# Eight batches woven node by node in the slots of a 17-tap convolution, with PSUM written in pairs 512 bytes apart

**Trace summary.** How to read it: one execution, slowest core, us unless ns; L and a number is a source line. 1 busy time by engine, 2 the same in 40 slices (tenths; PEclk the granted TensorE clock), 3 DMA queues, 4 the chain that set the end, 5 groups by cost and what they waited for, 6 DMA issues and landing times.

```text
span 293.6 us, 5038 instructions
## 1 busy us (share of the span) xinstructions
PE 285.9 (97%) x1500; PEld 238.1 (81%) x1500; DVE 246.2 (84%) x690; ACT 200.6 (68%) x464; POOL 45.0 (15%) x79
## 2 busy tenths in 40 slices
PE   8999999999999999999999999999999999999991
PEld 6787788888887888888888889988888798888881
DVE  2799899889989988659999998749998997835795
ACT  2889655688884769478784769568884867724444
POOL 3000004301103060001101151001100334000113
PEclk9999999999999999999999999999999999999999
DMA  7502450461013232722213031542201041330002
GB/s 246 229 0 75 144 188 28 124 227 52 29 37 109 71 101 82 214 107 71 71 36 107 11 132 71 190 167 71 71 36 36 0 143 71 88 126 0 12 26 107
DMA packets 12256, 27.23 MB, mean 93 GB/s; under 512 B 1362, under 2 KB 2132, under 8 KB 12116
## 3 DMA queue, kind: packets, MB, share of 16 engines
q1 hardware_dynamic: 11956, 26.03, 26.6%
q10 hardware_dynamic: 288, 1.05, 1.0%
HBM read 22.88 MB, written 4.19 MB: 92 GB/s over the span
## 4 chain that ended last, share of the span: by engine, by line
PE 92%; DVE 4%; ACT 1%; issue 1%; POOL 1%; POOLq 0%; DVEq 0%
PE bank L379 89%; PE bank L650 2%; PE bank L432 1%; DVE first L1397 1%; DVE xr L1613 0%; DVE xr L1618 0%; ACT hn L988 0%; DVE first L1403 0%; POOL first L1074 0%; DVE xn L1410 0%; POOLq L85 0%; DVE hn L1606 0%; DVE hn L1426 0%; POOL first L1144 0%; ACT z L983 0%
## 5 line engine op out<-in xcount | busy, mean ns | idle before, releaser
L379 PE MATMUL bank<-x_hi,w_hl 128*128 128x512 f32 (+1 forms) x122 | 44.3, 404 | 0.0
L379 PE MATMUL bank<-ec_hi,w_hl 128*128 128x512 f32 (+1 forms) x98 | 35.6, 391 | 0.0
L1125 POOL TENSOR_TENSOR EF<-EF 128x132 f32<-128x132 f32 x12 | 6.5, 541 | 135.4 <-DVE EF L1299 135.4
L379 PEld LDWEIGHTS bank<-x_hi,w_hl 128*128 128x128 f32 x122 | 22.9, 188 | 4.7
L863 ACT ACTIVATE xn<-xn,first 128x128 f32<-128x128 f32 x48 | 19.1, 483 | 7.4 <-DVE first L1417 7.4
L379 PE MATMUL bank<-T_hi,cw_hi 128*128 128x256 f32 (+1 forms) x71 | 24.0, 338 | 0.0
L379 PE MATMUL bank<-x_lo,w_hl 128*128 128x512 f32 (+1 forms) x61 | 23.7, 388 | 0.0
L379 PE MATMUL bank<-ec_hi,cw_hi 128*128 128x512 f32 x56 | 23.1, 412 | 0.0
L379 PE MATMUL bank<-ec_lo,cw_hi 128*128 128x512 f32 x56 | 22.4, 400 | 0.0
L379 PE MATMUL bank<-ec_hi,cw_lo 128*128 128x512 f32 x56 | 22.3, 398 | 0.0
L379 PE MATMUL bank<-T_hi,cw_lo 128*128 128x256 f32 (+1 forms) x71 | 22.1, 311 | 0.0
(11 more groups left out here) (183 smaller groups left out, 833.7 us busy)
## 6 DMA issues: line engine op xcount, KB each, us to landing
adj<-adj_dram SPq DMA_DIRECT2D x16, 512.0 KB, 5.1
x<-xt_dram SPq DMA_DIRECT2D x16, 256.0 KB, 3.2
xn<-xn_dram SPq DMA_DIRECT2D x16, 256.0 KB, 4.9
out_dram<-xn SPq DMA_DIRECT2D x15, 256.0 KB, 2.1
xr<-xt_dram SPq DMA_DIRECT2D x12, 256.0 KB, 3.5
xn<-wcv_dram SPq DMA_DIRECT2D x1, 1024.0 KB, 7.4
xr<-xt_dram ACTq DMA_DIRECT2D x1, 768.0 KB, 6.1
EF<-wsm_dram SPq DMA_DIRECT2D x1, 512.0 KB, 3.2
```

Source lines behind the costliest of these rows:

```text
L379: return nc.tensor.matmul(out, lhs, rhs, start=start, stop=stop, skip_group_check=True)
L1125: nc.gpsimd.tensor_tensor(next_diff(k), even[:, :, 2:], odd[:, :, 0:HQ - 2], ALU.subtract).then_inc(odd_step, 1)
```

**Timings so far.**

| | before |
|---|---|
| median of 3 runs | 296.3 us (296.26 to 296.42) |
| profiled execution, span | 293.6 us |
| TensorE matmul busy | 285.9 us, 97%, 1500 instructions |
| TensorE weight load busy | 238.1 us, 81% |
| VectorE busy | 246.2 us, 84% |
| ScalarE busy | 200.6 us, 68% |
| chain that ended last | TensorE 92%, VectorE 4%, ScalarE 1% |
| one mix stage, 154.9 to 187.0 us: TensorE, VectorE, ScalarE busy | 32.10, 29.43, 22.80 us |
| granted TensorE clock | 1.00 in every stage looked at |

**Task.**

```python
xc = jnp.transpose(x, (0, 2, 1))                       # 32 x 128 x 256
h = jax.nn.relu(_bn(_conv1d(xc, conv1_w, 0), ...))     # 1 tap
h = _bn(_conv1d(h, conv2_w, 8), ...)                   # 17 taps, 128 x 128 each, padding 8
x_conv = jnp.transpose(jax.nn.relu(h + xc), (0, 2, 1))
...
msg = jax.nn.relu(x @ w_msg.T + b_msg)
x_nmp = jnp.einsum('bnm,bmd->bnd', jnp.exp(-dist) * mask, msg)
x_in = jnp.concatenate([x_conv, x_nmp], axis=-1)
# GRU gates r, z, n from x_in and x
return (1.0 - z) * nn_ + z * x      # then layernorm(x + this)
```

**Patch.** A slot's column order goes from chunk, node, graph of the pair to node, chunk, graph of the pair, so that all 8 graphs of a node lie together (32 bytes) and a tap is the same slot read 8 columns further on. A matmul reads 512 (or 256) contiguous columns and writes its results into the bank in the old order: pairs of columns, the four chunks 512 bytes apart. What writes or reads H and the slots chunk by chunk (relu1, the differences, the roundings) now does it in pairs of columns 32 bytes apart; `EF`, the place of the differences, keeps its order, except in the first group, where whole slots are formed. In the sums at the end of conv2 H is used as a plain buffer in chunk order. The tiles in SBUF are put in another order and start at multiples of 64 bytes; `c_hi` and `c_lo` have tiles of their own, apart from `ec`, and `m_hi` and `m_lo` hold one more chunk, so that the rounding of the second pair of sums doesn't wait for conv2.

```diff
-        T_hi, T_lo = sb("T_hi", [P, NT, NC, 3 * HQ], F32R), sb("T_lo", [P, NT, NC, 3 * HQ], F32R)
+        T_hi, T_lo = sb("T_hi", [P, NT, 3 * HS], F32R), sb("T_lo", [P, NT, 3 * HS], F32R)
...
-        m_hi, m_lo = sb("m_hi", [P, 2 * CH], F32R), sb("m_lo", [P, 2 * CH], F32R)
-        ec_hi, ec_lo = sb("ec_hi", [P, C + CH], F32R), sb("ec_lo", [P, C + CH], F32R)
-        c_hi, c_lo = ec_hi[:, CH:], ec_lo[:, CH:]
+        m_hi, m_lo = sb("m_hi", [P, 3 * CH], F32R), sb("m_lo", [P, 3 * CH], F32R)
+        ec_hi, ec_lo = sb("ec_hi", [P, NE, SL], F32R), sb("ec_lo", [P, NE, SL], F32R)
+        c_hi, c_lo = sb("c_hi", [P, C], F32R), sb("c_lo", [P, C], F32R)
...
+        def woven(t, k):
+            return t.rearrange("p (m k b) -> p k m b", k=NC, b=2)[:, k]
+        def woven_two(t, k):
+            return t.rearrange("p a (m k b) -> p a k m b", k=NC, b=2)[:, :, k]
...
+        def by_batch(t):
+            return t.rearrange("p (m k b) -> p m k b", k=NC, b=2)
+        def by_node(t):
+            return t.rearrange("p (k m b) -> p m k b", k=NC, b=2)
...
         def inner(c):
-            return H[:, c, :].rearrange("p (k m) -> p k m", k=NC)[:, :, 2 * JP:2 * JP + RUN]
+            return H[:, c, PW:PW + CH]
...
     (third, halves: as conv2 below, with 256 columns)
-                out = bank[:, :].rearrange("p (x h b) -> p h x b", h=2, b=2)
+                out = bank[:, :].rearrange("p (k x h b) -> p h x k b", k=NC, h=2, b=2)
...
-                    at = (2 * (t % 2) if i >= NTE else 1 + t % 2) * HQ + 2 * m
-                    vh, vl = (v[:, i, :, at:at + RUN // 2].rearrange("p k (m b) -> p k m b", b=2) for v in (T_hi, T_lo))
+                    at = (2 * (t % 2) if i >= NTE else 1 + t % 2) * HS + GB * m
+                    vh, vl = (by_batch(v[:, i, at:at + CH // 2]) for v in (T_hi, T_lo))
...
     (conv2)
-                        vh, vl = (whole(v, slot, QS)[:, :, 2 * t:2 * t + RUN]
+                        vh, vl = (whole(v, slot)[:, GB * t:GB * t + CH]
                                   for v in ((ec_hi, ec_lo) if slot < NE else (V_hi, V_lo)))
-                    last = three(out[:, :], cw_hi[:, w, :], cw_lo[:, w, :], vh, vl, n in SHARED and t == 0,
+                    last = three(by_node(out[:, :]), cw_hi[:, w, :], cw_lo[:, w, :], by_batch(vh), by_batch(vl), n in SHARED and t == 0,
                                  t == TG + extra - 1)
...
     (relu1)
-                dst = H[:, :, k * QS + 2 * JP:k * QS + 2 * JP + RUN]
+                dst = woven_two(H[:, :, PW:PW + CH], k)
...
     (sums_hi)
-                if pair < 2:
-                    act.wait_ge(conv2_done, NP * g + (4, 6)[pair])
+                if pair == 0:
+                    act.wait_ge(conv2_done, NP * g + 4)
...
     (late_hi; late_lo and the other roundings in the same way)
-                nc.scalar.activation(V_hi[:, :, k * QS:(k + 1) * QS], EF[:, k % 2, 4:6, :], ACT.Copy)
+                nc.scalar.activation(woven_two(V_hi[:, :, :], k), paired_two(EF[:, k % 2, 4:6, :]), ACT.Copy)
...
     (late_differences_e)
-                TT(EF[:, k % 2, 0:2, :], H[:, 0:2, cols], H[:, 2:4, cols], ALU.subtract)
+                TT(paired_two(EF[:, k % 2, 0:2, :]), low, high, ALU.subtract)
...
-    nc = bacc.Bacc("TRN2", target_bir_lowering=False, num_devices=1)
+    nc = bacc.Bacc("TRN2", target_bir_lowering=False, num_devices=1, dynamic_dma_scratch_size=2048)
```

More of the change, by code:

```diff
@@ L42 @@
 QS = SL // NC
-RUN = QS - 4 * JP
+PW = JP * GB
 KIND = 16
@@ L52 @@
 HQ = QS // 2
+HS = SL // 2
 S01, S02, S13, S23, S0123 = range(4, 9)
@@ L107, in build @@
         w_hi, w_lo = w_hl[:, 0], w_hl[:, 1]
+        idn = sb("idn", [P, P])
+        U = sb("U", [P, 2, MB, 4, 32], F32R)
+        LR = sb("LR", [P, 2, N], F32R)
+        msg = sb("msg", [P, GB, MB, P])
+        m_hi, m_lo = sb("m_hi", [P, 3 * CH], F32R), sb("m_lo", [P, 3 * CH], F32R)
+        ec_hi, ec_lo = sb("ec_hi", [P, NE, SL], F32R), sb("ec_lo", [P, NE, SL], F32R)
+        c_hi, c_lo = sb("c_hi", [P, C], F32R), sb("c_lo", [P, C], F32R)
+        ones_r, bmsg_r = m_hi[:, 0:P], m_hi[:, P:P + MW]
+        z, hn = sb("z", [P, 2, CH]), sb("hn", [P, 2, CH])
         first = sb("first", [P, P + MW + NPAR])
         w_first, wm, cst = first[:, 0:P], first[:, P:P + MW], first[:, P + MW:]
-        idn = sb("idn", [P, P])
         vec = sb("vec", [P, NVEC])
@@ L116, in build @@
         sq3, sq, sqn = sb("sq3", [P, MB * 4, 3]), sb("sq", [P, MB * 4, 1]), sb("sqn", [P, MB * 4, 1])
-        U = sb("U", [P, 2, MB, 4, 32], F32R)
-        LR = sb("LR", [P, 2, N], F32R)
-        msg = sb("msg", [P, GB, MB, P])
-        m_hi, m_lo = sb("m_hi", [P, 2 * CH], F32R), sb("m_lo", [P, 2 * CH], F32R)
-        ec_hi, ec_lo = sb("ec_hi", [P, C + CH], F32R), sb("ec_lo", [P, C + CH], F32R)
-        c_hi, c_lo = ec_hi[:, CH:], ec_lo[:, CH:]
-        ones_r, bmsg_r = m_hi[:, 0:P], m_hi[:, P:P + MW]
-        z, hn = sb("z", [P, 2, CH]), sb("hn", [P, 2, CH])
         A = [z[:, 0], r[:, 0], z[:, 1], r[:, 1]]
@@ L224, in both_blocks, with paired, paired_two, whole @@
             return bank[:, 0:MB * MW].rearrange("p (m c) -> p m c", m=MB)
-        def part(t, s, k):
[L227 to L239, removed]
+        def woven(t, k):
+            return t.rearrange("p (m k b) -> p k m b", k=NC, b=2)[:, k]
+        def woven_two(t, k):
+            return t.rearrange("p a (m k b) -> p a k m b", k=NC, b=2)[:, :, k]
+        def paired(t):
+            return t.rearrange("p (m b) -> p m b", b=2)
+        def paired_two(t):
+            return t.rearrange("p a (m b) -> p a m b", b=2)
+        def part(t, s, k):
+            return woven(t[:, s, :], k)
+        def whole(t, s):
+            return t[:, s, :] if s < NE else t[:, s - F0, :]
         def pair_sums(t, k):
[L243 to L246, removed]
+            if k == 0:
+                return (T_hi if t is m_hi else T_lo)[:, 0, 0:CH]
+            return t[:, (k - 1) * CH:k * CH]
         def tap_pairs(f):
@@ L472, in third @@
                     pe.wait_ge(tw_ready, 2)
-                bank = dist_bank[(0, 1, 0, 0)[i]][:, CH // 2 * (i == 3):CH // 2 * (i == 3) + CH // 2]
+                bank = by_node(dist_bank[(0, 1, 0, 0)[i]][:, CH // 2 * (i == 3):CH // 2 * (i == 3) + CH // 2])
                 taps = [(tw_hi[:, 2 * i + s], tw_lo[:, 2 * i + s], s) for s in range(2)]
@@ L477, in third @@
                 for wh, wl, s in taps:
-                    at = HQ * (i >= NTE) + 2 * s
-                    vh, vl = (t[:, i, :, at:at + RUN // 2] for t in (T_hi, T_lo))
+                    at = HS * (i >= NTE) + GB * s
+                    vh, vl = (by_batch(t[:, i, at:at + CH // 2]) for t in (T_hi, T_lo))
                     last = three(bank, wh, wl, vh, vl, s == 0, False)
@@ L490, in halves @@
                     m = t // 2
-                    at = (2 * (t % 2) if i >= NTE else 1 + t % 2) * HQ + 2 * m
-                    vh, vl = (v[:, i, :, at:at + RUN // 2].rearrange("p k (m b) -> p k m b", b=2) for v in (T_hi, T_lo))
-                    last = three(out[:, t % 2].rearrange("p (k m) b -> p k m b", k=NC), cw_hi[:, w, :], cw_lo[:, w, :],
-                                 vh, vl, False, t == TG + extra - 1)
+                    at = (2 * (t % 2) if i >= NTE else 1 + t % 2) * HS + GB * m
+                    vh, vl = (by_batch(v[:, i, at:at + CH // 2]) for v in (T_hi, T_lo))
+                    last = three(out[:, t % 2], cw_hi[:, w, :], cw_lo[:, w, :], vh, vl, False, t == TG + extra - 1)
                 last.then_inc(conv2_done, 1)
@@ L530, in conv2 @@
                     if slot in THIRD:
-                        vh, vl = (v[:, THIRD[slot], :, 2 * t:2 * t + RUN] for v in (T_hi, T_lo))
+                        vh, vl = (v[:, THIRD[slot], GB * t:GB * t + CH] for v in (T_hi, T_lo))
                     else:
-                        vh, vl = (whole(v, slot, QS)[:, :, 2 * t:2 * t + RUN]
+                        vh, vl = (whole(v, slot)[:, GB * t:GB * t + CH]
                                   for v in ((ec_hi, ec_lo) if slot < NE else (V_hi, V_lo)))
-                    last = three(out[:, :], cw_hi[:, w, :], cw_lo[:, w, :], vh, vl, n in SHARED and t == 0,
+                    last = three(by_node(out[:, :]), cw_hi[:, w, :], cw_lo[:, w, :], by_batch(vh), by_batch(vl), n in SHARED and t == 0,
                                  t == TG + extra - 1)
@@ L750, in relu1 @@
                 act.wait_ge(conv1_done, 4 * g + k + 1)
-                src = (conv1_first_bank[k] if first else conv1_bank)[:, :].rearrange("p (c m) -> p c m", c=PH)
-                dst = H[:, :, k * QS + 2 * JP:k * QS + 2 * JP + RUN]
+                src = (conv1_first_bank[k] if first else conv1_bank)[:, :].rearrange("p (c m b) -> p c m b", c=PH, b=2)
+                dst = woven_two(H[:, :, PW:PW + CH], k)
                 nc.scalar.activation(dst, src, ACT.Relu, bias=v(SH1), scale=v(SC1)).then_inc(h_ready, 1)
@@ L798, in h3_hi @@
                 act.wait_ge(h_ready, 4 * g + k + 1)
```

(79 more changed lines are left out.)

**Effect.** The kernel needs nearly the same time, 0.37% less.

The changed kernel takes 295.31 us (294.77 to 295.54, 7 runs) against 296.3 us (295.97 to 296.42, 7 runs): ratio 0.9963, 95% interval 0.9955 to 0.9972, so 1.0 us less. The profiled execution's span goes from 293.6 to 292.8 us.

A forecast was written before the change was run, and what follows sets the result against it. TensorE, busy in 97% of the span and 92% of the chain, was taken as the bound; 1.5 us at full width plus 0.9 us at half width saved 2.4 us, less a little for VectorE, giving 294.2 us, between 292.3 and 297.5.

The forecast's parts named there:

- some 10 ns a matmul: Conv2 taps: ill-placed matmuls cost about 10 ns more at either width; aligning all saves 1.5 + 0.9 = 2.4 us.
- a nanosecond saved on TensorE as a nanosecond at the end: Conv2: TensorE, busy in 97% of the span, 92% of the chain, so a matmul saved is time saved at the end.
- a little is lost where VectorE ends last: Conv2 stage: VectorE, 92% busy, sometimes ends last and loses a little of the 2.4 us; no separate size stated.
- pairs 32 bytes apart would be free: VectorE and ScalarE slot accesses: no cost expected, since pairs 16 bytes apart took VectorE 295 ns against 293 ns.
- The way to the other side that the prediction named: Conv2's PSUM writes in pairs 512 bytes apart: 20 ns on 561 matmuls, 11 us more, 305 us; chance of slower 0.22.

**Why the prediction was right in its direction and the gain came to half.**

Where the gain is. Conv2's matmuls, three to a tap (one weight position of the convolution), read a slot, the stored operand in SBUF, from a start that moves with the tap. Before, it moved by 8 bytes, and a tap whose start lies 8 bytes off a multiple of 16 took 0.72 us for its three 512-column matmuls, a well-placed one 0.69 us; at 256 columns it was 0.38 against 0.35 us. The prediction put that at some 10 ns a matmul, and 2.4 us in all. This step held: inside a product the taps now take 0.69 to 0.70 us, and 0.35 to 0.36 us at half width. With VectorE relieved in both kernels, which is told below, the conv2 stages of groups 2 to 4 take 34.16 us each after the change and 34.81 before it, and that of the first group 38.91 and 39.28 us: 2.3 us in all. In the kernel before, with nothing but the starts moved to multiples of 32 bytes, the time fell by 1.15 us, to 295.08 us. That this equals the time of the whole change (295.31 us) is partly chance: there the pairs cost time and the gates gained some, as told further down. The Trainium skill, "SBUF — State Buffer", section "Door 1: The DMA port swizzle", speaks of 16-byte lines in SBUF, with a cost for each access that crosses to a new line; this case's trace fits lines of that size, with 0.72 us for a read 8 bytes off and 0.69 us for one 16 bytes off.

Where the other half went, the main cause. The prediction took a nanosecond saved on TensorE as a nanosecond at the end, because TensorE was busy for 97% of the span and made 92% of the chain, and allowed only that "a little is lost where VectorE ends last", some 0.3 us between its sum of 2.4 us and its 294.2 us. That is the step that failed, by its size: 1.1 us were lost there. In a conv2 stage of groups 2 to 4, TensorE runs from the first product to the second pair of gathers in 21.12 to 21.14 us before the change; VectorE is busy for 20.43 us of that. The two were nearly level, as TensorE takes 21.00 us there with VectorE relieved. After the change TensorE, with VectorE relieved, needs 20.62 us there, but VectorE's sequence (differences, low parts, masks, residual, statistics, sums) is as long as ever, and the stretch takes 21.17 us; with only the taps moved it takes 21.08 to 21.11 us. What was saved in it, three times some 0.4 us, became TensorE's wait for VectorE. The proof is the pair of runs in which VectorE was relieved (12 of the layer norm's 16 row statistics a stage left out, one mask moved behind the work that TensorE waits for): the changed kernel then takes 293.75 us and the kernel before 295.87 us, a gain of 2.1 us where it was 1.0. With the mask moved alone TensorE's wait ahead of the half-width sums that several products share vanished, a later one on VectorE took its place (1.4 us in three stages), and the time stayed at 295.39 us. The chain that ended last points the same way (VectorE 4% before, 25% after), but proves nothing by itself: with only the taps moved it stays at 4%, although the stretch is as long.

What did come through is the stretch behind those gathers, where VectorE has room (busy for 11.20 of 13.81 us): 13.81 us before, 13.51 to 13.54 us after, 0.87 us over three groups.

Accesses in pairs. The prediction read from pairs 16 bytes apart (295 against 293 ns on VectorE) that pairs 32 bytes apart would be free. They aren't: relu1 on ScalarE rose from 772 to 852 ns, a rounding from 432 to 492 ns, and VectorE's operations by about 4 to 6% (293 to 306 and 430 to 457 ns). With these accesses put back to runs of a chunk, these durations came back (774, 432, 293 and 430 ns) and the kernel took 294.44 us, 0.9 us less. Of that the profiled executions, which differ by 0.6 us, show 0.08 us in each of the three stages that VectorE paces, which is part of the same wait, and 0.24 us at the start of the kernel, where relu1 and the roundings stand ahead of the first conv2 matmul. The second figure is rough, as the start also moves for another reason, told below.

PSUM. The way to the other side that the prediction named, pairs 512 bytes apart slowing accumulation by 20 ns a matmul, didn't come: with contiguous writes a full-width tap still took 0.70 and 0.69 us. The Trainium skill, the same page and section, gives PSUM lines of 8 bytes, two fp32 values, and holds that any non-contiguous access pattern there slows matmuls significantly; for pairs of fp32 values the run shows no such cost, and the measurement decides.

Sides that the prediction left out cancel in part. The gates behind groups 2 and 3 gained 0.06 to 0.14 us each (33.55 to 33.41 and 33.49 us), and the last gates 0.12 us. With only the taps moved the gates behind groups 2 and 3 didn't gain (33.53 and 33.57 us), so this belongs to another part of the change; the new tile order and the tiles of their own are candidates, and which it was wasn't separated. Against it stand two losses. Up to the first conv2 matmul it is 0.31 us, of which 0.29 us arise between the first two matmuls of conv1, 0.56 us apart before and 0.85 us after; in the profiles of the changed kernel and its variants that distance lay between 0.43 and 0.85 us with no edit there. In the first gates it is 0.25 us, nearly all that the first group had gained. There TensorE comes sooner to a wait for VectorE's last low part of the graph sums, which ends at 57.45 us: the matmul behind this wait starts at 57.51 us, 0.44 us after the one ahead of it, where it was 0.23 us before. With only the taps moved these gates took 33.81 us as well, where they took 33.59 before, so by the timelines this loss too lies with VectorE and not with the new layout; no run tested it.

**What to carry to other kernels.**

Where a matmul reads a sliding window, place the step of the window on a multiple of 16 bytes; here a read 8 bytes off cost about 10 ns a matmul at 256 and at 512 columns alike. A share of 97% for one engine says that it is never far from the end, not that it alone sets it: before pricing a saving on it, look stage by stage at the next engine's busy time in that stretch, since one at 97% there (20.43 of 21.14 us) took the saving here. If a wait is moved and the time stays, look for the next wait on the same engine before giving up the theory.

**What the runs showed of the hardware.**

The write side of TensorE was indifferent to pairs of fp32 values 512 bytes apart (0.70 and 0.69 us to a full-width tap either way). ScalarE minded pairs 32 bytes apart most, 60 ns more on 272 elements a partition (432 to 492 ns) and 80 ns on 512 (772 to 852 ns), where VectorE lost 27 ns on 272 (430 to 457 ns). Pairs 16 bytes apart had cost VectorE nothing (295 against 293 ns for 136 elements), so that one distance said little of another.
